# A graph-attention layer on one core: one block of value products a group, the fourth output behind the next queries

## The chip, the core and the metric

The kernel runs on one NeuronCore of a Trainium2 chip. The metric is the device time of one execution in microseconds; before the change it is 617.9 us, the median of three runs (617.75 to 618.24).

## What is computed

There are 64 graphs of 128 nodes with 384 features. Each goes through one attention layer with 12 heads of 32, the adjacency added to the logits, and then a residual and a layer norm:

```python
q = (x @ Wq.T).reshape(B, N, 12, 32)
k = (x @ Wk.T).reshape(B, N, 12, 32)
v = (x @ Wv.T + bv).reshape(B, N, 12, 32)
a = einsum('bnhd,bmhd->bhnm', q, k) * 384**-0.5 + adj[:, None]
a = softmax(where(all(a == 0, -1), -inf, a), -1)   # then nan_to_num
o = einsum('bhnm,bmhd->bnhd', a, v).reshape(B, N, 384)
y = layernorm(x + o @ Wo.T + bo)
```

## The kernel before

The 64 graphs are 16 **groups** of four. Features are cut into three **chunks** c of 128 (four heads each). A **unit** u = 4c + b is one chunk of one graph, so a group has 12 units, u = 0..11. Each engine's order is written out by hand in a function `body(g, ...)`, with semaphores between engines. A body has three **steps** s = 0, 1, 2. Group 0 has its own code; group 1 is written out; groups 2 to 14 are a loop (13 passes of the same code); group 15 and a closing body are written out.

Projections are made exact by splitting each operand in a high and a low part (`xT_hi`, `xT_lo`, `w_hi`, `w_lo`) and adding three products: high times high, low weight times high, high weight times low input. All of one projection's three products of one kind come one after another, so the low part of the input is needed only in the last third.

What each engine does in step s of group g:

- **TensorE** (line in brackets): `scores(g, s)` [793], 32 records of small products that use 32 rows of the array each; a first half (two query/key projections [757] in step 0, three v projections [767] in step 1, three output projections of group g-1 [777] in step 2); `transposes` of the probabilities of the step before [802]; a second half (two query/key projections in step 0, one v and one output projection in step 1, the first two query/key projections of group g+1 in step 2). Ahead of each `scores` stands one `values` [814], the products of probabilities and v for one chunk, 32 records that use 32 columns of the array each: chunk 1 of group g-1 in step 0, chunk 2 of g-1 in step 1, chunk 0 of g in step 2.
- **VectorE (DVE)**: `minus_logits` [466] takes scores from PSUM, adds the negated adjacency and makes the row maxima, four units a step. `absolute_max` [474], `inverse_of_sums` [480] and `masked_inverse` [487] give `row_scale`; 480 and 487 together are `scale_of_rows`. It also writes v to SBUF [505], the low half of the head outputs `oT_lo` [496], the residual y [526], the statistics [535, 540, 544], the normalised rows [547], and `xT_hi` of the next group (`round_xT` [512], three casts, at the end of step 1, ahead of `scale_of_rows` of unit 7).
- **ScalarE (ACT)**: the exponentials [337], four instructions a unit; copies of queries and keys [347], of the transposed probabilities [353] and `oT_hi` [360]. In step 2 its order is exponentials of units 8 and 9, `round_oT`, four copies of transposed probabilities, exponentials of unit 10, copy of the next group's first keys, exponentials of unit 11, copy of its first queries. `scores(g + 1, 0)` waits for this last copy.
- **GpSimd (POOL)**: `scale` [265], which multiplies the probabilities of each unit by `row_scale`, and which `transposes` wait for; bias additions `add_bo` [255] at the head of step 0; `low_xT` [270], three subtractions that make `xT_lo` of the next group, at the head of step 2; the negated adjacency [239]; the inverse deviation [310].
- **SyncE (SP)** issues the loads and stores: the next group's transposed input, its adjacency, the store of group g-2, then the residual input of group g after the last residual of g-1.

PSUM has eight banks: four `ps_scores` (also used by the transposes), one `ps_oT` for `values`, three `ps_proj` for all projections. `QK_BANK`, `V_BANK` and `OUT_BANK` say which projection uses which. `probs_T` is a ring of four units.

The transposes of step s wait for all four `minus_logits` of that step, since both use the `ps_scores` banks:

```python
pe.wait_ge(logits_done, at(g, UNITS, GB * s + GB - 1))
if t := chunk_of(g, s - 1, prev, cur):
    transposes(*t)
second_half(g, s, nxt)
```

Of the kernel before, what the change touches and what calls it, by code (L numbers as in the profile page):

```python
# [17 lines left out]
def graph_attention(nc, x, xT, adj, wqT, wkT, wvT, woT, bv, bo, out):  # L18
# [10 lines left out]
    A_RING, E_RING, PT_RING = 4, 12, 4  # L29
# [4 lines left out]
    with ctx:  # L34
# [56 lines left out]
        V_BANK = (1, 2, 0, 1)  # L91
        OUT_BANK = (2, 0, 1, 2)
# [20 lines left out]
        bo_added = sem("bo_added")  # L113
        qk_product = sem("qk_product")
# [38 lines left out]
        def oT_slot(g, c):  # L153

            return NC + c if c < 2 and known(g, GROUPS - 1) else c

# [11 lines left out]
        def _(sp):  # L168
# [32 lines left out]
            def body(g, prev2, prev, cur, nxt):  # L201
# [19 lines left out]
            def first_group():  # L221
                body(0, prev2=False, prev=False, cur=True, nxt=True)

# [4 lines left out]
        def _(pool):  # L228
# [28 lines left out]
            def add_bo_last(b):  # L257
                if b == 0:
                    pool.wait_ge(x_last_loaded, 16)
                nc.gpsimd.tensor_tensor(x_last[:, b], x_last[:, b], bo_rows[:], ALU.add).then_inc(bo_added, 1)  # L260
# [17 lines left out]

            def first_group():
# [12 lines left out]
            def body(g, prev2, prev, cur, nxt):  # L292
                for s in range(STEPS):
                    if prev and cur and s == 0:
                        for b in range(GB):
                            add_bo(g - 1, b)
                    if cur and not nxt and s == 1:
                        for b in range(GB):
                            add_bo_last(b)
                    if nxt and cur and s == 2:  # L300
                        for kc in range(NC):
                            low_xT(g + 1, kc)
                    for j in range(GB):
# [4 lines left out]
                        if prev and cur and s == 2 and j == 3:  # L308
                            pool.wait_ge(var_eps_done, at(g - 1, 1, 0))
                            nc.gpsimd.tensor_tensor(inv_std[:], var_eps[:], neg_half[:], ALU.pow).then_inc(inv_std_done, 1)  # L310
# [10 lines left out]
        def _(act):  # L321
# [27 lines left out]
            def copy_probs_T(g, u):  # L349
                act.wait_ge(transposed, at(g, UNITS, u))  # L350
                if u % GB == 0 and not (known(g, 0) and u == 0):
                    act.wait_ge(values_done, at(g, STEPS, u // GB - 1))
# [3 lines left out]
            def round_oT(g, c, first):  # L356
# [3 lines left out]
                nc.scalar.copy(oT_hi[:, oT_slot(g, c)], ps_oT[:]).then_inc(oT_hi_done, 1)  # L360
# [43 lines left out]
            def body(g, prev2, prev, cur, nxt):  # L404
                for s in range(STEPS):
                    w = chunk_of(g, s - 2, prev, cur)
                    if w and s < 2 and (prev2 or s):
                        round_oT(*w, first=False)
# [7 lines left out]
                    if w and s == 2:  # L416
                        round_oT(*w, first=False)
# [3 lines left out]
                    if cur:  # L421
                        exp_unit(g, GB * s + 2, prev)
                        if s == 0:
                            copy_qk(g, 4)
                        if s == 2 and nxt:
                            copy_qk(g + 1, 0)
# [9 lines left out]
        def _(dve):  # L436
# [57 lines left out]
            def low_oT(g, c):  # L494
                dve.wait_ge(oT_hi_done, at(g, STEPS, c))
                nc.vector.tensor_tensor(oT_lo[:, oT_slot(g, c)], ps_oT[:], oT_hi[:, oT_slot(g, c)].bitcast(F32), ALU.subtract) \  # L496
# [17 lines left out]
            def first_probs_T(u):  # L514
                dve.wait_ge(transposed, at(0, UNITS, u))
                if u >= GB:
                    dve.wait_ge(values_done, at(0, STEPS, u // GB - 1))
# [10 lines left out]
            def last_residual(g, b, bank):  # L528
                dve.wait_ge(out_product, at(g, GB, b))
                dve.wait_ge(bo_added, at(g, GB, b))  # L530
# [6 lines left out]
            def mean_and_variance(g, b):  # L537
                dve.wait_ge(w_lo_done["q"], 2)
                dve.wait_ge(stats_done, at(g, GB, b))
# [123 lines left out]
            def body(g, prev2, prev, cur, nxt):  # L663
# [3 lines left out]
                for s in range(STEPS):  # L667
# [3 lines left out]
                    w = chunk_of(g, s - 2, prev, cur)  # L671
                    if w and s < 2:
                        low_oT(*w)
                    if cur:
                        logits_waits(g, s)
                    if cur and s < 2 and (prev2 or s):
                        masked_inverse(*((g, GB - 1) if s else (g - 1, UNITS - 1)))
                    if prev and cur and s == 2:
                        residual(g - 1, 0, ps_proj[OUT_BANK[0]])
                    if cur:  # L680
                        for j in range(GB):
                            minus_logits(g, GB * s + j)
                            if j == 1 and s == 0 and not prev2:
                                scale_of_rows(g - 1, UNITS - 1)
                    if cur and s == 1:
                        v_copy(g, 0)
                        v_copy(g, 1)
                    if prev and cur and s == 2:
                        residual(g - 1, 1, ps_proj[OUT_BANK[1]])
                        residual(g - 1, 2, ps_proj[OUT_BANK[2]])  # L690
                    if cur:
                        absolute_max(g, GB * s)
                        scale_of_rows(g, GB * s)
                    if cur and s == 1:
                        v_copy(g, 2)
                    if prev and cur and s == 2:
                        residual(g - 1, 3, ps_proj[OUT_BANK[3]])
                    if cur:
                        absolute_max(g, GB * s + 1)
                        scale_of_rows(g, GB * s + 1)  # L700
                    if w and s == 2:
                        low_oT(*w)
                    if prev and cur and s == 2:
                        for b in range(GB):
                            statistics(g - 1, b, y)
                    if prev2 and s == 0:
# [3 lines left out]
                    if cur:  # L710
                        absolute_max(g, GB * s + 2)
                        absolute_max(g, GB * s + 3)
                    if prev and cur and s == 2:
                        for b in range(GB):
                            mean_and_variance(g - 1, b)
                        var_plus_eps(g - 1, 0, GB, var_eps_done)
                    if cur and s == 1:
                        v_copy(g, 3)
                    if cur:
                        scale_of_rows(g, GB * s + 2)  # L720
                    if nxt and cur and s == 1:
                        for kc in range(NC):
                            round_xT(g + 1, kc)
                    if cur and (s == 0 or s == 2):
                        inverse_of_sums(g, GB * s + 3)
                    if cur and nxt and s == 1:
# [4 lines left out]
        def _(pe):  # L731
# [50 lines left out]
            def scores(g, c, prev):  # L782
                pe.wait_ge(qk_copied, at(g, 2 * NC, 2 * c + 1))
                if known(g, GROUPS - 1) and c == 2:

                    pe.wait_ge(probs_T_done, at(g, UNITS, GB - 1))
# [18 lines left out]
            def values(g, c, very_first):  # L805
# [3 lines left out]
                if not very_first:  # L809
                    pe.wait_ge(oT_lo_done, at(g, STEPS, c - 1))  # L810
                for b in range(GB):
                    for h in range(HC):
                        ch = (c * HC + h) * HD
                        last = pe.matmul(ps_oT[h * HD:(h + 1) * HD, b * N:(b + 1) * N], v[:, b, ch:ch + HD],  # L814
                                         probs_T[:, b, h], start=True, stop=True)
                last.then_inc(values_done, 1)

            def first_half(g, s, outs=(1, 2, 3)):
# [6 lines left out]
                if s == 1:  # L825
                    for b in range(3):
                        pe.wait_ge(qk_copied, at(g, 2 * NC, 3 + b))
# [145 lines left out]
```

## Time and profile before

| | |
|---|---|
| median of three runs | 617.9 us |
| the profiled execution | 618.6 us, its span 616.7 us |
| TensorE matmul, weight load | 605.9 us (98%), 533.7 us (87%) |
| VectorE | 558.5 us (91%) |
| ScalarE | 473.3 us (77%) |
| GpSimd | 372.2 us (60%) |
| granted TensorE clock | 0.998 of full |
| HBM | 72 GB/s over the span |

Busy shares tell only how much an engine has to do. The chain of work that ended last tells which engine set the end, and the timeline of one group tells how much room the others have at each hand-over.

### The profile page before, as it was taken

How to read it: one execution, taken by the hardware profiler on the slowest of the kernel's cores; microseconds unless marked ns; L12 is line 12 of the kernel's file. 1: busy time of each engine (PE TensorE's matmuls, PEld its weight loads, DVE VectorE, ACT ScalarE, POOL GpSimd, SP SyncE). 2: the span in 40 equal slices, each digit the busy share in tenths (PEclk: the TensorE clock that was granted, in tenths of full speed). 3: DMA queues.
4: the chain of work that ended last, by engine and by line, in shares of the span. 5: the costliest groups of instructions: out<-in, count | busy, mean ns of one | idle time of the engine just before them, and what ended most of it. 6: DMA issues, size and time to landing. Idle time of an engine off the chain costs nothing.

```text
span 616.7 us, 19081 instructions
## 1 busy us (share of the span) xinstructions
PE 605.9 (98%) x5882; PEld 533.7 (87%) x5882; DVE 558.5 (91%) x2555; ACT 473.3 (77%) x1876; POOL 372.2 (60%) x392
## 2 busy tenths in 40 slices
PE   8999999999999999999999999999999999999995
PEld 7878989889898988989889798898989889898895
DVE  5997998999899999999999989998999999999997
ACT  3988786887868877787687868878688777877891
POOL 2675674756657467583656747576574665837752
PEclk9999999999999999999999999999999999999999
DMA  8220031311303122031310313113031210313102
GB/s 274 94 70 2 3 119 54 119 51 35 125 10 119 51 95 75 0 119 51 119 51 3 116 51 119 51 42 126 3 119 51 104 66 0 119 51 104 53 2 103
DMA packets 30695, 44.99 MB, mean 73 GB/s; under 512 B 1232, under 2 KB 28368, under 8 KB 30672
## 3 DMA queue, kind: packets, MB, share of 16 engines
q1 hardware_dynamic: 30672, 44.70, 21.0%
q8 instruction: 12, 0.20, 0.1%
q14 instruction: 11, 0.09, 0.1%
HBM read 32.11 MB, written 12.58 MB: 72 GB/s over the span
## 4 chain that ended last, share of the span: by engine, by line
PE 96%; DVE 2%; POOL 1%; issue 1%; ACT 0%; POOLq 0%; DVEq 0%
PE ps_proj L757 31%; PE ps_proj L767 17%; PE ps_proj L777 17%; PE ps_scores L802 14%; PE ps_scores L793 8%; PE ps_oT L814 8%; DVE neg_logits L466 1%; PE ps_scores L868 1%; POOL xT_lo L270 1%; PE ps_proj L737 0%; PE ps_proj L741 0%; PE ps_proj L739 0%; ACT probs L337 0%; ACT q_sb L347 0%; POOL probs L265 0%
## 5 line engine op out<-in xcount | busy, mean ns | idle before, releaser
L337 ACT ACTIVATE probs<-neg_logits,neg_max 128x128 f32<-128x128 f32 x768 | 300.3, 404 | 96.5 <-DVE neg_max L466 96.3
L265 POOL TENSOR_TENSOR probs<-probs,row_scale 128x512 f32<-128x512 f32 x192 | 203.9, 1065 | 218.5 <-DVE row_scale L487 218.1
L466 DVE CUSTOM_DVE_ANT_0 neg_logits<-ps_scores,neg_adj 128x128 f32<-128x128 f32 x768 | 165.9, 286 | 2.1 <-PE ps_scores L793 2.1
L337 ACT ACTIVATION_READ_ACCUMULATOR probs<-neg_logits,neg_max 128x1 f32 x768 | 153.8, 200 | 0.0
L474 DVE TENSOR_REDUCE abs_max<-neg_logits 128x4 f32<-128x512 f32 x192 | 126.2, 677 | 0.0
L353 ACT COPY probs_T<-ps_scores 128x512 f32<-128x512 f32 x188 | 96.4, 601 | 17.9 <-PE ps_scores L802 17.8
L802 PE MATMUL ps_scores<-ident,probs 128*128 128x128 f32 x768 | 91.7, 273 | 0.7 <-DVE neg_max L466 0.7
L802 PEld LDWEIGHTS ps_scores<-ident,probs 128*128 128x128 f32 x768 | 86.5, 141 | 4.4 <-DVE neg_max L466 1.1
L777 PE MATMUL ps_proj<-wo_hi,oT_hi 128*128 128x384 f32 x189 | 65.9, 349 | 0.0
L466 DVE DVE_READ_ACCUMULATOR2_ANT neg_max<- 128x1 f32 x768 | 64.0, 83 | 0.0
L777 PE MATMUL ps_proj<-wo_hi,oT_lo 128*128 128x384 f32 x189 | 64.0, 338 | 0.0
L777 PE MATMUL ps_proj<-wo_lo,oT_hi 128*128 128x384 f32 x189 | 64.0, 338 | 0.0
L255 POOL TENSOR_TENSOR x_rows<-x_rows,bo_rows 128x384 f32<-128x384 f32 x60 | 58.8, 1010 | 0.0
L270 POOL TENSOR_TENSOR xT_lo<-xT_raw,xT_hi 128x512 fp32r<-128x512 f32 x45 | 57.1, 1294 | 0.0
L793 PE MATMUL ps_scores<-k_sb,q_sb 32*128 32x128 f32 x1536 | 56.3, 283 | 0.7 <-ACT q_sb L347 0.7
L793 PEld LDWEIGHTS ps_scores<-k_sb,q_sb 32*128 32x128 f32 x1536 | 47.2, 186 | 10.7 <-issue 9.6
L487 DVE SCALAR_TENSOR_TENSOR row_scale<-abs_max,inv_sum 128x4 f32<-128x4 f32 x192 | 47.2, 246 | 6.3
L814 PEld LDWEIGHTS ps_oT<-probs_T,v 128*32 128x32 f32 x1536 | 39.0, 109 | 15.6 <-issue 14.6
L496 DVE TENSOR_TENSOR oT_lo<-ps_oT,oT_hi 128x512 fp32r<-128x512 f32 x48 | 33.0, 688 | 21.2 <-ACT oT_hi L360 21.2
L814 PE MATMUL ps_oT<-probs_T,v 128*32 128x128 f32 x1536 | 51.9, 276 | 0.2 <-DVE probs_T L518 0.2
L547 DVE TENSOR_SCALAR y<-y,mean_var,inv_std 128x384 f32<-128x384 f32 x60 | 46.1, 827 | 1.1 <-POOL inv_std L310 1.1
L767 PE MATMUL ps_proj<-wv_hi,xT_hi 128*128 128x384 f32 x192 | 46.8, 352 | 0.0
(81 smaller groups left out, 1051.7 us busy)
## 6 DMA issues: line engine op xcount, KB each, us to landing
xT_raw<-in_xT SPq DMA_DIRECT2D x15, 768.0 KB, 5.6
x_rows<-in_x SPq DMA_DIRECT2D x15, 768.0 KB, 4.6
out<-y SPq DMA_DIRECT2D x15, 768.0 KB, 3.6
adj_raw<-in_adj SPq DMA_DIRECT2D x16, 256.0 KB, 3.6
xT_raw<-in_xT SPq DMA_DIRECT2D x3, 256.0 KB, 4.3
x_last<-in_x SPq DMA_DIRECT2D x1, 768.0 KB, 5.9
out<-y_last SPq DMA_DIRECT2D x4, 192.0 KB, 2.0
wv_raw<-in_wvT SPq DMA_DIRECT2D x1, 576.0 KB, 7.5
```

The source lines that it names most:

```text
L265: nc.gpsimd.tensor_tensor(e, e, row_scale[:, u % E_RING].unsqueeze(2).to_broadcast([P, HC, N]), ALU.mult).then_inc(probs_scaled, 1)
L270: nc.gpsimd.tensor_tensor(xT_lo[:, kc], xT_raw[:, kc], xT_hi[:, kc].bitcast(F32), ALU.subtract).then_inc(xT_lo_done, 1)
L337: last = nc.scalar.activation(probs[:, r, h], neg_logits[:, u % A_RING, h], ACT.Exp, scale=-1.0, bias=neg_max[:, r, h:h + 1], accum_out=ex ...
L353: nc.scalar.copy(probs_T[:, u % PT_RING].rearrange("p h n -> p (h n)"), ps_scores[u % GB][:]) \
L466: last = nc.vector.tensor_tensor_reduce(out=neg_logits[:, u % A_RING, h], in0=ps_scores[h][:, b * N:(b + 1) * N], in1=neg_adj[:, b], scale ...
L474: nc.vector.tensor_reduce(abs_max[:, u % E_RING], neg_logits[:, u % A_RING], AX_X, ALU.max, apply_absolute_value=True).then_inc(abs_done, 1)
L757: last = pe.matmul(ps_proj[QK_BANK[i]][:], parts[n][0][:, kc, cols], parts[n][1][:, kc], start=(n == 0 and kc == 0), stop=(n == 2 and kc = ...
L767: last = pe.matmul(ps_proj[V_BANK[b]][:, 0:HID], x_part[:, kc, nodes], w_part[:, kc], start=(n == 0 and kc == 0), stop=(n == 2 and kc == N ...
L777: last = pe.matmul(bank[:, 0:HID], o_part[:, oT_slot(g, kc), nodes], w_part[:, kc], start=(kc == 0 and n == 0), stop=(kc == NC - 1 and n = ...
L793: last = pe.matmul(ps_scores[h][:, nodes], q_sb[head, c, nodes], k_sb[head, c, nodes], start=True, stop=True)
L802: last = pe.transpose(ps_scores[b][:, h * N:(h + 1) * N], probs[:, u % E_RING, h], ident[:])
L814: last = pe.matmul(ps_oT[h * HD:(h + 1) * HD, b * N:(b + 1) * N], v[:, b, ch:ch + HD], probs_T[:, b, h], start=True, stop=True)
```

## The change

Seven edits belong together.

1. In groups 2 to 15 the three `values` of group g-1 come in one block ahead of `scores(g, 1)`. For that `probs_T` keeps 12 units, and chunks 1 and 2 go to the `ps_proj` banks 2 and 1 (`oT_bank`). `round_oT` and `low_oT` are three in a row as well. Groups 0 and 15 keep their values apart.
2. In step 2 TensorE makes output projections 1 and 2, then the first keys of group g+1, then the transposes, then the first queries of g+1, and then output projection 3. Its residual goes to step 0 of the next body, with the statistics, variances, inverse deviation and normalisation of that group behind it.
3. `low_xT` moves from the head of step 2 to step 1, behind `scale` of unit 6 and ahead of `scale` of unit 7.
4. `add_bo` moves from the head of step 0 to the head of step 1, and in the last group the additions for the last group come at the head of step 0, with a semaphore of their own.
5. ScalarE's order in step 2 is: exponentials of units 8, 9, 10, copy of the next first keys, four copies of transposed probabilities, exponentials of unit 11, copy of the next first queries.
6. SyncE issues the load of x for group g-1 in body g, ahead of the store of g-2.
7. The banks of the projections and the waits for them are put to the new order.

The core of the diff:

```diff
-    A_RING, E_RING, PT_RING = 4, 12, 4
+    A_RING, E_RING, PT_RING = 4, 12, 12
...
-        V_BANK = (1, 2, 0, 1)
-        OUT_BANK = (2, 0, 1, 2)
+        V_BANK = (0, 2, 1, 2)
+        OUT_BANK = (0, 1, 2, 2)
...
+        def oT_bank(g, c):
+            return ps_oT if c == 0 or known(g, 0) or known(g, GROUPS - 1) else ps_proj[3 - c]
...
@@ SyncE, body @@
+                if prev2 and cur:
+                    sp.wait_ge(y_done, at(g - 2, GB, GB - 1))
+                    load_x(g - 1)
                 if prev2:
                     store(g - 2)
-                if cur and nxt:
-                    if prev:
-                        sp.wait_ge(y_done, at(g - 1, GB, GB - 1))
-                    load_x(g)
...
@@ GpSimd, body @@
-                    if prev and cur and s == 0:
+                    if prev and cur and s == 1:
                         for b in range(GB):
                             add_bo(g - 1, b)
-                    if cur and not nxt and s == 1:
+                    if cur and not nxt and s == 0:
                         for b in range(GB):
                             add_bo_last(b)
-                    if nxt and cur and s == 2:
-                        for kc in range(NC):
-                            low_xT(g + 1, kc)
                     for j in range(GB):
                         if cur:
                             scale(g, GB * s + j)
+                        if prev2 and cur and s == 0 and j == 0:
+                            inverse_deviation(g - 2)
+                        if cur and nxt and s == 1 and j == 2:
+                            for kc in range(NC):
+                                low_xT(g + 1, kc)
...
@@ ScalarE, body @@
+                    elif prev2 and s == 1:
+                        for c in range(NC):
+                            round_oT(g - 1, c, first=False)
...
+                        if s == 2 and nxt:
+                            exp_unit(g, GB * s + 2, prev)
+                            copy_qk(g + 1, 0)
...
                     if t := chunk_of(g, s - 1, prev, cur):
                         for j in range(GB):
                             copy_probs_T(t[0], GB * t[1] + j)
...
@@ VectorE, body @@
+                    elif prev2 and s == 1:
+                        for c in range(NC):
+                            low_oT(g - 1, c)
...
+                    if s == 0 and prev2:
+                        residual(g - 2, 3, ps_proj[OUT_BANK[3]])
...
@@ TensorE @@
         def values(g, c, very_first):
...
+                one_by_one = known(g, 0) or known(g, GROUPS - 1)
+                if not very_first and (c == 0 or one_by_one):
                     pe.wait_ge(oT_lo_done, at(g, STEPS, c - 1))
+                if c and not one_by_one:
+                    pe.wait_ge(qk_copied, at(g + 1, 2 * NC, 5 - c))
...
         def first_half(g, s, nxt, outs=(1, 2)):
...
-                        pe.wait_ge(*((v_done, at(g, GB, b + 1)) if b < 3 else (y_done, at(g - 1, GB, 0))))
+                        pe.wait_ge(*((v_done, at(g, GB, (0, 2, 3)[b])) if b < 3 else (y_done, at(g - 1, GB, 2))))
...
+                    if nxt:
+                        pe.wait_ge(y_done, at(g - 1, GB, 0))
+                        project_qk(g + 1, 0)
...
         def second_half(g, s, prev2, nxt):
...
                 if s == 2 and nxt:
-                    for i in range(2):
-                        pe.wait_ge(y_done, at(g - 1, GB, 1 + i))
-                        project_qk(g + 1, i)
+                    pe.wait_ge(y_done, at(g - 1, GB, 1))
+                    project_qk(g + 1, 1)
+                    pe.wait_ge(y_done, at(g - 1, GB, 2))
+                    project_out(g - 1, 3, ps_proj[OUT_BANK[3]])
...
@@ TensorE, body @@
-                    if w := chunk_of(g, s - 2, prev, cur):
-                        values(*w, very_first=False)
+                    if known(g, 1) and s < 2:
+                        values(0, s + 1, very_first=False)
+                    elif prev2 and s == 1:
+                        for c in range(STEPS):
+                            values(g - 1, c, very_first=False)
                     scores(g, s, prev)
-                    first_half(g, s)
+                    first_half(g, s, nxt)
```

## Rows read from the trace of the kernel before

**Rows 1.** The page's chain that ended last, shares of the span by engine

```profile
PE 96%; DVE 2%; POOL 1%; issue 1%; ACT 0%; POOLq 0%; DVEq 0%
```

**Rows 2.** Chain that ended last, one group: start us, us, what

```profile
156.09 1.10 PE ps_scores L793 x32
157.19 4.40 PE ps_proj L757 x18
161.59 1.75 PE ps_scores L802 x16
163.34 4.21 PE ps_proj L757 x18
167.54 1.01 PE ps_oT L814 x32
168.56 1.10 PE ps_scores L793 x32
...
180.47 1.10 PE ps_scores L793 x32
...
193.49 1.10 PE ps_scores L793 x32
```

**Rows 3.** Timeline, weight loads of one values and the scores behind it

```profile
155.01 0.81 PEld L814 LDWEIGHTS ps_oT<-probs_T,v 128*32 128x32 f32 x32 [0.36 <-issue]
156.02 0.98 PEld L793 LDWEIGHTS ps_scores<-k_sb,q_sb 32*128 32x128 f32 x32 [0.20 <-issue]
```

**Rows 4.** Timeline, VectorE, end of step 1, head of step 2: start us, us, [idle before]

```profile
179.09 1.94 DVE L512 CAST xT_hi<-xT_raw 128x512 fp32r<-128x512 f32 x3
...
181.90 0.56 DVE L526 TENSOR_TENSOR y<-ps_proj,x_rows 128x384 f32<-128x384 f32 x1 [0.58 <-PE ps_scores L793]
182.37 0.28 DVE L466 CUSTOM_DVE_ANT_0 neg_logits<-ps_scores,neg_adj 128x128 f32<-128x128 f32 x1
```

**Rows 5.** Timeline, GpSimd, the same stretch

```profile
179.16 1.26 POOL L265 TENSOR_TENSOR probs<-probs,row_scale 128x512 f32<-128x512 f32 x1 [1.48 <-DVE row_scale L487]
...
182.39 3.81 POOL L270 TENSOR_TENSOR xT_lo<-xT_raw,xT_hi 128x512 fp32r<-128x512 f32 x3
```

**Rows 6.** Line 512 over the loop: min/median/max ns of one cast

```profile
L512 DVE CAST xT_hi<-xT_raw x42: 414/428/1265, 66.7 to 554.6; 128x512 fp32r<-128x512 f32 x42
```

**Rows 7.** Timeline, VectorE and GpSimd, four normalisations beside two scalings

```profile
163.61 3.17 DVE L547 TENSOR_SCALAR y<-y,mean_var,inv_std 128x384 f32<-128x384 f32 x4
...
163.64 2.15 POOL L265 TENSOR_TENSOR probs<-probs,row_scale 128x512 f32<-128x512 f32 x2
```

**Rows 8.** Timeline, GpSimd and VectorE in group 0

```profile
34.44 3.79 POOL L270 TENSOR_TENSOR xT_lo<-xT_raw,xT_hi 128x512 fp32r<-128x512 f32 x3
...
35.77 1.25 DVE L487 SCALAR_TENSOR_TENSOR row_scale<-abs_max,inv_sum 128x4 f32<-128x4 f32 x1
```

**Rows 9.** Timeline, ScalarE, step 2

```profile
183.33 0.41 ACT L337 ACTIVATE probs<-neg_logits,neg_max 128x128 f32<-128x128 f32 x1 [3.13 <-DVE neg_max L466]
...
186.05 0.39 ACT L337 ACTIVATE probs<-neg_logits,neg_max 128x128 f32<-128x128 f32 x1
...
186.57 0.59 ACT L360 CAST oT_hi<-ps_oT 128x512 fp32r<-128x512 f32 x1
187.06 2.06 ACT L353 COPY probs_T<-ps_scores 128x512 f32<-128x512 f32 x4
...
192.54 0.59 ACT L347 COPY q_sb<-ps_proj 128x512 f32<-128x512 f32 x1
```

**Rows 10.** Chain that ended last, group 0, queries to scores

```profile
11.43 0.59 ACT q_sb L347
...
12.07 1.22 PE ps_scores L793 x32
```

**Rows 11.** Timeline, VectorE and TensorE, last group, residual 2 and output 3

```profile
598.88 0.55 DVE L526 TENSOR_TENSOR y<-ps_proj,x_rows 128x384 f32<-128x384 f32 x1
...
599.02 0.44 PE L777 MATMUL ps_proj<-wo_hi,oT_hi 128*128 128x384 f32 x1
```

More of the change, by code:

```diff
@@ L405, in body @@
                 for s in range(STEPS):
-                    w = chunk_of(g, s - 2, prev, cur)
-                    if w and s < 2 and (prev2 or s):
-                        round_oT(*w, first=False)
+                    if known(g, 1) and s == 1:
+                        round_oT(0, 2, first=False)
+                    elif not cur and s < 2:
+                        round_oT(g - 1, s + 1, first=False)
+                    elif prev2 and s == 1:
+                        for c in range(NC):
+                            round_oT(g - 1, c, first=False)
                     if cur:
@@ L415, in body @@
                             copy_qk(g, 3)
-                    if w and s == 2:
-                        round_oT(*w, first=False)
+                        if s == 2 and nxt:
+                            exp_unit(g, GB * s + 2, prev)
+                            copy_qk(g + 1, 0)
+                        if s == 2 and not nxt:
+                            round_oT(g, 0, first=False)
                     if t := chunk_of(g, s - 1, prev, cur):
@@ L670, in body @@
                         continue
[L671 to L676, printed above, removed]
+                    if known(g, 1) and s < 2:
+                        low_oT(0, s + 1)
+                    elif prev2 and s == 1:
+                        for c in range(NC):
+                            low_oT(g - 1, c)
@@ L677, in body @@
+                    logits_waits(g, s)
+                    if s < 2 and (prev2 or s):
                         masked_inverse(*((g, GB - 1) if s else (g - 1, UNITS - 1)))
-                    if prev and cur and s == 2:
+                    if s == 2:
                         residual(g - 1, 0, ps_proj[OUT_BANK[0]])
[L680 to L684, printed above, removed]
@@ L685, in body @@
-                    if cur and s == 1:
+                    for j in range(GB):
+                        minus_logits(g, GB * s + j)
+                        if j == 1 and s == 0 and not prev2:
+                            scale_of_rows(g - 1, UNITS - 1)
+                    if s == 0 and prev2:
+                        residual(g - 2, 3, ps_proj[OUT_BANK[3]])
+                    if s == 1:
                         v_copy(g, 0)
                         v_copy(g, 1)
-                    if prev and cur and s == 2:
+                    if s == 2:
@@ L701, in body @@
-                    if w and s == 2:
-                        low_oT(*w)
-                    if prev and cur and s == 2:
+                    absolute_max(g, GB * s)
+                    scale_of_rows(g, GB * s)
+                    if s == 0 and prev2:
+                        statistics(g - 2, 3, y)
+                    if s == 1:
+                        v_copy(g, 2)
+                    if s == 0 and prev2:
+                        dve.wait_ge(stats_done, at(g - 2, GB, GB - 1))
+                    absolute_max(g, GB * s + 1)
@@ L704, in body @@
+                    scale_of_rows(g, GB * s + 1)
+                    if s == 0 and prev2:
                         for b in range(GB):
+                            mean_and_variance(g - 2, b, waited=True)
+                        var_plus_eps(g - 2, 0, GB, var_eps_done)
+                    if s == 2:
+                        for b in range(3):
                             statistics(g - 1, b, y)
-                    if prev2 and s == 0:
+                    absolute_max(g, GB * s + 2)
+                    absolute_max(g, GB * s + 3)
@@ L707, in body @@
+                    if s == 1:
+                        v_copy(g, 3)
+                    scale_of_rows(g, GB * s + 2)
+                    if s == 0 and prev2:
                         dve.wait_ge(inv_std_done, at(g - 2, 1, 0))
@@ L709, in body @@
                             normalise(b, y)
[L710 to L721, printed above, removed]
+                    if nxt and s == 1:
                         for kc in range(NC):
                             round_xT(g + 1, kc)
-                    if cur and (s == 0 or s == 2):
+                    if s == 0 or s == 2:
                         inverse_of_sums(g, GB * s + 3)
-                    if cur and nxt and s == 1:
+                    if nxt and s == 1:
                         scale_of_rows(g, GB * s + 3)
@@ L813, in values, with first_half @@
                         ch = (c * HC + h) * HD
-                        last = pe.matmul(ps_oT[h * HD:(h + 1) * HD, b * N:(b + 1) * N], v[:, b, ch:ch + HD],
-                                         probs_T[:, b, h], start=True, stop=True)
+                        last = pe.matmul(oT_bank(g, c)[h * HD:(h + 1) * HD, b * N:(b + 1) * N], v[:, b, ch:ch + HD],
+                                         probs_T[:, GB * c + b, h], start=True, stop=True)
                 last.then_inc(values_done, 1)
-            def first_half(g, s, outs=(1, 2, 3)):
+            def first_half(g, s, nxt, outs=(1, 2)):
                 if s == 0:
@@ L826, in first_half @@
                     for b in range(3):
-                        pe.wait_ge(qk_copied, at(g, 2 * NC, 3 + b))
+                        if b == 0:
+                            pe.wait_ge(qk_copied, at(g, 2 * NC, 5))
+                        else:
+                            pe.wait_ge(oT_lo_done, at(g - 1, STEPS, b))
                         project_v(g, b)
```

80 lines of the change are left out of this document (37 added, 43 removed).

## The prediction

> **What bounds the kernel now.** I read the chain of work that ended last first: 96% of it is TensorE [rows 1]. One group in that chain is `scores` to `scores` of the next group, 156.09 to 193.49, 37.40 us, with no other engine in it [rows 2]. So TensorE sets the pace, and the other engines live in its shadow. What matters is how much shadow, and for that I read one engine at a time at the hand-overs. VectorE, in step 2, stood idle for 0.58 us until the scores came [rows 4]. ScalarE started the exponentials of unit 8 at 183.33, 0.96 us behind the first `minus_logits` of that step, which was at 182.37 [rows 4, 9], and its last piece of the step, the copy of the next group's queries, started at 192.54 and took 0.59 [rows 9]. The scores that wait for it started at 193.49 in the chain. So in a period of 37.4 VectorE has half a microsecond of room there, and ScalarE about a quarter (a copy takes 0.64 to the scores, below). The first record of `scores` starts 0.07 ahead of the chain's piece (156.02 against 156.09) [rows 2, 3]; below I count from first records, so step 1 starts at 168.49 and the period is the same.
>
> **Value products in one block.** Three blocks of 1.01 us each [rows 2] come together. In a block the weight loads run for 0.81 us and then stand 0.20 idle before the scores [rows 3]. A block that follows another of its kind costs between 0.81 (the loads run on) and 1.01 (it pays as before). I take 0.87, near the lower end, since its loads are of one shape: 0.28 us less TensorE work a period, 37.12. Price if wrong: nothing gained, +0.28.
>
> But the block now stands whole between `scores` 0 and `scores` 1 of a body. Before: 1.10 + 4.40 + 1.75 + 4.21 + 1.01 = 12.47 us. After: the same with 1.01 + 2 x 0.87 = 2.75 for the last term, 14.21. From `scores` 1 on, the step's work on VectorE and ScalarE starts 1.74 later against the period's start, and has that much less time until the next group's first scores. So I work out whether it still fits.
>
> **From scores 1 to the first `minus_logits` of step 2.** Nothing in step 1 of VectorE's order is changed up to the three casts, and it is set by hand-overs from TensorE that keep their distance to `scores` 1. So the old times hold as offsets, and I keep the old clock. The casts start at 179.09; their median is 428 ns, the greatest of each three 1265 ns [rows 4, 6]. That one met the POOL scaling of unit 6, 179.16 to 180.42 [rows 5], and ended, at about 180.70, 0.28 after it. The same is seen twice elsewhere: four normalisations took 3.17 us beside two scalings back to back that themselves took 2.15 [rows 7], and a `masked_inverse` that started in the middle of `low_xT` took 1.25 us [rows 8], where one takes 0.16 alone. VectorE's instructions from SBUF to SBUF stand while a GpSimd operation runs, and the two engines take turns.
>
> Before, nothing followed the scaling of unit 6 on GpSimd, and `low_xT` (three of 1.26 to 1.29 us, 3.81 in all) ran from 182.39, beside `minus_logits`, which reads PSUM and isn't held up [rows 5]. Now `low_xT` follows that scaling at once, as its first cast is done by then. The first subtraction runs from about 180.56 (behind the second cast) to 181.85. The third cast, which ended at 181.03 [rows 4], ends at 181.85 + 0.28 = 182.13, 1.10 late. The second subtraction runs from 181.99 to 183.28. The `masked_inverse` of unit 7, which ended at 181.32 (181.90 less 0.58 idle), would start at 182.26, and is held to 183.30: 1.98 late in all. The residual could have started at 181.24 and now starts at 183.22; with 0.47 for it (181.90 to 182.37) `minus_logits` starts at 183.69. That is 15.20 us behind `scores` 1. Nothing else holds it: the new step 2 starts 1.01 earlier than 180.47, as no values stand ahead of it.
>
> The Trainium skill ("SBUF — State Buffer", section "SBUF: two separate sides") says that VectorE and GpSimd share a pair of ports that is locked for a whole instruction, to whichever asks first, while the other fully blocks. It speaks against this edit, and by it the sum is as above, since the subtraction asks before the third cast; were the port shared by bandwidth, the second rival's sum would be nearer.
>
> **From there to the next group's scores.** `minus_logits` to the copy of the queries was 182.37 to 192.54, 10.17 us, all on ScalarE in a fixed order. `round_oT` and the wait before it (186.05 + 0.39 = 186.44 to 187.06) leave that step [rows 9], 0.62 less. The reordering of unit 10 changes no sum. From the start of that copy to the scores it takes 12.07 - 11.43 = 0.64, where the scores wait for it [rows 10]. Together 10.17 - 0.62 + 0.64 = 10.19.
>
> So the period is 14.21 + 15.20 + 10.19 = 39.6, against 37.12 of TensorE work. The transposes of step 2 will wait for `logits_done` first, and `scores` 0 for the copy of the queries next; the two waits share some 2.5 us.
>
> **Other edits.** `add_bo` goes from step 0 to step 1, beside `minus_logits`, which it can't hold; it ends as unit 4's `row_scale` is due. Cost 0; if `masked_inverse` of unit 4 meets its last addition, VectorE loses less than one subtraction of 1.29 us [rows 5], of which the wait for the last v product hides a part. Residual 3, its statistics and the normalisation go to step 0, where they now meet the wait for exponentials of unit 2; VectorE must then be done before `low_oT` and scores 1, which come 1.74 later than before. Cost 0. The three `round_oT` and `low_oT` lie between the block and the scores of step 1: cost 0, and one for one in the period if they're late. SyncE's load of x now waits for residual 3 in step 0 and is needed by `add_bo` only in step 1; behind it in SyncE's queue stands only the store, which waits for the normalisation, later still. Cost 0; if a load were late, `add_bo` and the scaling of unit 4 behind it would be, one for one.
>
> **The sum.** Thirteen loop bodies: 13 x (39.6 - 37.4) = 28.7. Group 1 has no block of three; from its `scores` 1 the rest takes 15.20 + 10.19 = 25.39 where it took 193.49 - 168.56 = 24.93: +0.5. Group 15 has the block but none of the rest: +1.7. In it output 3 must now wait for residual 2, which ended at 598.88 + 0.55 = 599.43, while output 3 started at 599.02 [rows 11]: +0.4. Group 0 keeps its order: 0. Total 31.3. The profiled execution took 618.6 (span 616.7) and would take 649.9; the median of the runs is 0.7 lower, so 649.
>
> **Rivals.** (1) *The plan works and TensorE stays the bound* (faster). Its place is the stretch from `scores` 1 to the copy of the queries; it decides if that stretch is at most 37.12 - 14.21 = 22.9 us, where I have 25.4. Then 13 x -0.28, group 1 -2.0, group 15 +1.7: -3.9, 614. For it speaks that TensorE has 96% of the chain [rows 1]; against it that even with no collision I get 23.4. The Trainium skill ("TensorEngine Tiling (Array Packing)", section "Key Properties") says that a change of tiling mode drains the engine, so fewer changes help; by that alone it would be this case. 0.06. (2) *The casts aren't held up*: `minus_logits` at 181.24 + 0.47 = 181.71, 13.2 behind `scores` 1, period 37.6. 13 x 0.22, group 1 -1.5, +2.1 at the end: +3.5, 621. Against it stand [rows 6 to 8]. 0.08. (3) *VectorE gets the port first after the second cast*: only `masked_inverse` is held, to about 182.0; `minus_logits` at 182.4, period 38.3: 13 x 0.9 - 0.8 + 2.1 = +13, 631. Against it: turns were taken in [rows 7]. 0.12. (4) *My chain* 0.68, with 653 at its upper end, where the value blocks save nothing. Left are 0.05 for something slower still and 0.01 for no difference.
>
> **How the numbers follow.** 649 is that of (4). The range 629 to 655 takes in (3) and (4), 8 in 10, with 2 us beyond each. A measurement of this kernel can tell 0.2%, 1.2 us, from no change. Faster than that: (1) with a little for an error in the chain, 0.07; within it 0.02; slower 0.91.
>
> **What would show it.** The chain should be ScalarE and VectorE to a third or more. A period should be 39.6 us, `scores` 0 to `scores` 1 14.2, and 25.4 from there. `scores` 0 should wait for `q_sb`, the transposes of step 2 for `minus_logits`. Two casts in three, and `masked_inverse` of unit 7, should take over 1.2 us and about 1.0. A period near 37.1 with all in TensorE would make it wrong; so would casts of 0.43 us beside `low_xT`.

## The result and the profile after

The changed kernel takes 650.7 us (650.1 to 650.8, five runs) against 617.9: ratio 1.052, 95% interval 1.051 to 1.053. The profiled execution has a span of 648.7 us. The prediction said 649. Some executions of one kernel below (e5) ran at a lower granted clock than its others and took longer; times and ratios leave those out.

The page's busy times and the chain that ended last, of the changed kernel:

```profile
PE 607.9 (94%) x5882; PEld 533.6 (82%) x5882; DVE 568.6 (88%) x2555; ACT 473.7 (73%) x1876; POOL 378.4 (58%) x392
...
PE 53%; ACT 25%; DVE 12%; issue 8%; POOL 1%; ACTq 1%; DVEq 0%; POOLq 0%
```

Hardly any engine is busier. VectorE's 10 us more are a balance: its casts took 42.5 us in all for 27.2 and `row_scale` 50.7 for 47.2, as these instructions stand longer (below), while the normalisation, in its new place, took 34.8 for 46.1. What changed is the chain. TensorE was 96% of it [rows 1] and is 53%. This is one group's stretch of TensorE's timeline (start us, us, what, and the idle time before it):

```profile
160.96 1.17 PE L809 MATMUL ps_scores<-k_sb,q_sb 32*128 32x128 f32 x32 [1.11 <-ACT q_sb L357]
...
172.41 1.08 PE L834 MATMUL ps_oT<-probs_T,v 128*32 128x128 f32 x32
173.31 1.93 PE L834 MATMUL ps_proj<-probs_T,v 128*32 128x128 f32 x64
175.17 1.17 PE L809 MATMUL ps_scores<-k_sb,q_sb 32*128 32x128 f32 x32
...
193.88 1.96 PE L818 MATMUL ps_scores<-ident,probs 128*128 128x128 f32 x16 [0.98 <-DVE neg_max L483]
...
200.64 0.61 PE L809 MATMUL ps_scores<-k_sb,q_sb 32*128 32x128 f32 x12 [1.12 <-ACT q_sb L357]
```

The last row's window ended in the middle of the scores. The period is 200.64 - 160.96 = 39.68 us, where it was 37.40 [rows 2]. TensorE waits twice in it: 0.98 us at the transposes of step 2 for the last `minus_logits`, 1.12 at `scores` 0 for the copy of the queries. These idle times count from the modelled end of the record before; from start to start the period is 2.65 us longer than the 37.03 that the same order takes without them (e6 below), where the forecast had 2.5. Scores 1 starts at 175.17 (the row of the chain is 0.07 later), 14.21 us behind scores 0.

The end of step 1 and the head of step 2 on VectorE and GpSimd, the rows that answer to [rows 4] and [rows 5]:

```profile
185.70 3.04 DVE L530 CAST xT_hi<-xT_raw 128x512 fp32r<-128x512 f32 x3
...
188.86 1.05 DVE L504 SCALAR_TENSOR_TENSOR row_scale<-abs_max,inv_sum 128x4 f32<-128x4 f32 x1
189.84 0.54 DVE L542 TENSOR_TENSOR y<-ps_proj,x_rows 128x384 f32<-128x384 f32 x1
190.30 0.27 DVE L483 CUSTOM_DVE_ANT_0 neg_logits<-ps_scores,neg_adj 128x128 f32<-128x128 f32 x1
```

```profile
185.77 1.26 POOL L270 TENSOR_TENSOR probs<-probs,row_scale 128x512 f32<-128x512 f32 x1 [1.41 <-DVE row_scale L504]
186.99 4.15 POOL L275 TENSOR_TENSOR xT_lo<-xT_raw,xT_hi 128x512 fp32r<-128x512 f32 x3
```

The three casts take 3.04 us where they took 1.94, and `row_scale` of unit 7 takes 1.05 where 0.16 is its time alone. `minus_logits` starts at 190.30, 15.13 behind scores 1; before it was 13.88 (182.37 less 168.49). Over the whole run the cast's median went from 428 ns [rows 6] to 1264:

```profile
L530 DVE CAST xT_hi<-xT_raw x42: 425/1264/1515, 66.6 to 584.0; 128x512 fp32r<-128x512 f32 x42
```

And ScalarE's timeline from there:

```profile
191.25 0.40 ACT L347 ACTIVATE probs<-neg_logits,neg_max 128x128 f32<-128x128 f32 x1 [4.44 <-DVE neg_max L483]
...
195.89 0.56 ACT L357 COPY k_sb<-ps_proj 128x512 f32<-128x512 f32 x1
196.36 2.02 ACT L364 COPY probs_T<-ps_scores 128x512 f32<-128x512 f32 x4
198.27 0.41 ACT L347 ACTIVATE probs<-neg_logits,neg_max 128x128 f32<-128x128 f32 x1
...
199.82 0.58 ACT L357 COPY q_sb<-ps_proj 128x512 f32<-128x512 f32 x1
```

It idles 4.44 us for `minus_logits` and then runs without a break to the copy at 199.82, 9.52 us behind the first `minus_logits`.

From the start of that copy to the scores that wait for it, it takes 200.64 - 199.82 = 0.82 us, and so, within 0.01, at the head of every pass of the loop. The same hand-over to group 15, whose code stands behind the loop, took 0.63:

```profile
596.63 0.58 ACT L357 COPY q_sb<-ps_proj 128x512 f32<-128x512 f32 x1
...
597.26 0.39 PE L809 MATMUL ps_scores<-k_sb,q_sb 32*128 32x128 f32 x4 [0.93 <-ACT q_sb L357]
```

### The profile page after: what moved, and what is told of

It reads as the page before. It is cut to its first block, busy times and chain, and to the rows that moved or that the text cites. A ratio compares the mean times of both kernels' runs of the same rounds, so it can differ in the third digit from the quotient of the medians.

```text
span 648.7 us, 19061 instructions
## 1 busy us (share of the span) xinstructions
PE 607.9 (94%) x5882; PEld 533.6 (82%) x5882; DVE 568.6 (88%) x2555; ACT 473.7 (73%) x1876; POOL 378.4 (58%) x392
## 4 chain that ended last, share of the span: by engine, by line
PE 53%; ACT 25%; DVE 12%; issue 8%; POOL 1%; ACTq 1%; DVEq 0%; POOLq 0%
PE ps_proj L773 20%; ACT probs L347 16%; PE ps_proj L783 12%; ACT probs_T L364 6%; PE ps_scores L818 6%; DVE xT_hi L530 6%; PE ps_scores L809 5%; PE ps_proj L834 4%; DVE neg_logits L483 3%; PE ps_oT L834 2%; DVE y L542 1%; ACT q_sb L357 1%; ACT k_sb L357 1%; PE ps_proj L793 1%; DVE inv_sum L497 1%
## 5 line engine op out<-in xcount | busy, mean ns | idle before, releaser
L347 ACT ACTIVATION_READ_ACCUMULATOR probs<-neg_logits,neg_max 128x1 f32 x768 | 149.8, 195 | 0.0
L818 PE MATMUL ps_scores<-ident,probs 128*128 128x128 f32 x768 | 92.4, 273 | 14.7 <-DVE neg_max L483 14.7
L504 DVE SCALAR_TENSOR_TENSOR row_scale<-abs_max,inv_sum 128x4 f32<-128x4 f32 x192 | 50.7, 264 | 33.2 <-PE ps_scores L809 27.6
L809 PE MATMUL ps_scores<-k_sb,q_sb 32*128 32x128 f32 x1536 | 56.3, 283 | 16.3 <-ACT q_sb L357 16.3
L483 DVE DVE_READ_ACCUMULATOR2_ANT neg_max<- 128x1 f32 x768 | 62.5, 81 | 0.0
L275 POOL TENSOR_TENSOR xT_lo<-xT_raw,xT_hi 128x512 fp32r<-128x512 f32 x45 | 61.9, 1403 | 0.0
L497 DVE RECIPROCAL inv_sum<-exp_sum 128x4 f32<-128x4 f32 x192 | 32.5, 169 | 20.6 <-ACT probs L347 20.6
L773 PE MATMUL ps_proj<-xT_hi,wk_hi 128*128 128x512 f32 x141 | 44.7, 425 | 0.2 <-ACT xT_hi L378 0.2
L783 PE MATMUL ps_proj<-wv_hi,xT_lo 128*128 128x384 f32 x192 | 43.9, 337 | 0.0
L783 PE MATMUL ps_proj<-wv_lo,xT_hi 128*128 128x384 f32 x192 | 43.8, 337 | 0.0
```

Of the source, the lines that this page charges most:

```text
L275: nc.gpsimd.tensor_tensor(xT_lo[:, kc], xT_raw[:, kc], xT_hi[:, kc].bitcast(F32), ALU.subtract).then_inc(xT_lo_done, 1)
L347: last = nc.scalar.activation(probs[:, r, h], neg_logits[:, u % A_RING, h], ACT.Exp, scale=-1.0, bias=neg_max[:, r, h:h + 1], accum_out=ex ...
L483: last = nc.vector.tensor_tensor_reduce(out=neg_logits[:, u % A_RING, h], in0=ps_scores[h][:, b * N:(b + 1) * N], in1=neg_adj[:, b], scale ...
L773: last = pe.matmul(ps_proj[QK_BANK[i]][:], parts[n][0][:, kc, cols], parts[n][1][:, kc], start=(n == 0 and kc == 0), stop=(n == 2 and kc = ...
L783: last = pe.matmul(ps_proj[V_BANK[b]][:, 0:HID], x_part[:, kc, nodes], w_part[:, kc], start=(n == 0 and kc == 0), stop=(n == 2 and kc == N ...
L809: last = pe.matmul(ps_scores[h][:, nodes], q_sb[head, c, nodes], k_sb[head, c, nodes], start=True, stop=True)
```

## The experiments

The theory: one chain sets the period, from scores 1 over VectorE's step 1 to `minus_logits` of step 2, over ScalarE's step 2 to the copy of the queries. The block stands ahead of it (+1.7 us). In it is what is called the collision here: the casts and `masked_inverse` of unit 7 stand while GpSimd subtracts. ScalarE's order is its tail. The rivals are with each run. All ratios are to the kernel before, run on the same chip beside them.

**e1: low_xT back to the head of step 2.**

```diff
-                        if cur and nxt and s == 1 and j == 2:
-                            for kc in range(NC):
-                                low_xT(g + 1, kc)
...
+                    if nxt and cur and s == 2:        # ahead of the loop over j
+                        for kc in range(NC):
+                            low_xT(g + 1, kc)
```

> The changed kernel with low_xT put back to the head of step 2. Theory: the loss is one chain from scores 1 of a group to the copy of the next group's queries, and 1.4 us of it are casts and masked_inverse of unit 7 standing behind low_xT. Then minus_logits of step 2 starts 13.2 us behind scores 1 and not 15.2, but the last third of the next group's first keys product on TensorE waits some 1.1 us for xT_lo; period 38.3 us where it is 39.7, in all about 631 us. Rival: the delay in step 1 comes from the bias additions or the three low halves there, and low_xT's place is nothing; then it stays at 650 or goes up by TensorE's new wait.

Measured: 629.9 us, ratio 1.019 (1.017 to 1.021). `minus_logits` starts 13.4 us behind scores 1, the period is 38.2, and TensorE's waits name the reason, as expected:

```profile
PE ps_proj L773 <- POOL xT_lo L275: 13.4, 15, 1.0
```

**e2: low_xT too short to hold anything.** From group 2 on it makes 2 of 512 columns; the others keep what group 1 left, so this kernel does not compute the layer.

```diff
-                nc.gpsimd.tensor_tensor(xT_lo[:, kc], xT_raw[:, kc], xT_hi[:, kc].bitcast(F32),
+                cols = slice(0, 512) if known(g, 1) else slice(0, 2)
+                nc.gpsimd.tensor_tensor(xT_lo[:, kc, cols], xT_raw[:, kc, cols], xT_hi[:, kc, cols].bitcast(F32),
```

> The changed kernel, in which low_xT of groups 2 to 15 makes only the first 2 of 512 columns of each chunk (the rest keep what group 1 left). Nothing else is moved. Theory: GpSimd's operation is then too short to hold VectorE, the last two casts and masked_inverse take their usual 0.4 and 0.16 us, minus_logits of step 2 starts 13.2 us behind scores 1, period 37.6 us, about 621 us. Rival: the collision is beside the path; then 645 to 650.

Measured: 626.3 us, ratio 1.013 (1.012 to 1.015). The collision is gone: the casts' time as before, `row_scale` 0.17. VectorE's timeline, the same stretch as above:

```profile
217.96 1.94 DVE L531 CAST xT_hi<-xT_raw 128x512 fp32r<-128x512 f32 x3
...
220.02 0.17 DVE L505 SCALAR_TENSOR_TENSOR row_scale<-abs_max,inv_sum 128x4 f32<-128x4 f32 x1
220.38 0.56 DVE L543 TENSOR_TENSOR y<-ps_proj,x_rows 128x384 f32<-128x384 f32 x1 [0.19 <-issue]
```

So 24 of the 33 us go with it. The other 5 us against the forecast are 0.2 us a period in which VectorE issues nothing ahead of the residual (the 0.19 above; before, the wait for the scores covered it [rows 4]), and 0.15 us more from `minus_logits` to scores 0, the hand-over shown above.

**e3: copy of the queries ahead of the exponentials of unit 11** (ScalarE's body, one call moved up).

> The changed kernel with ScalarE's copy of the next group's first queries ahead of the exponentials of unit 11. Theory: scores 0 waits 1.1 us for that copy and nothing else; with it early TensorE's own work is next, period 38.4 to 38.5 us, about 634 us. Rival: the wait of the transposes for minus_logits is the whole loss and the copy only follows; then what is gained at the copy is lost to the later exponentials of unit 11, and it stays at 648 to 650.

Measured: 634.9 us, ratio 1.028 (1.026 to 1.029); period 38.6. TensorE's waits for `q_sb` fall from 16.3 to 0.7 us, those of the transposes for `minus_logits` stay (14.6 after 14.7):

```profile
PE ps_scores L818 <- DVE neg_max L483: 14.6, 15, 1.0
...
PE ps_scores L809 <- ACT q_sb L357: 0.7, 1, 0.7
```

This link alone takes 16 of the 33 us away; the collision is still there and holds TensorE at the transposes.

**e4: the three casts on ScalarE**, behind the exponentials of unit 7 (the function `next_round_xT` itself is not shown).

```diff
-                    if nxt and s == 1:                # VectorE
-                        for kc in range(NC):
-                            round_xT(g + 1, kc)
...
+                        if s == 1 and nxt:            # ScalarE, behind exp_unit(g, GB * s + 3)
+                            for kc in range(NC):
+                                next_round_xT(g + 1, kc)
```

> The changed kernel with the three casts of the next input (round_xT) on ScalarE, behind the exponentials of unit 7, and no longer on VectorE. Theory: VectorE no longer stands behind low_xT (masked_inverse of unit 7 comes before it), minus_logits starts 12.9 us behind scores 1, low_xT is done 16.1 behind it where the keys product needs it at 16.7; period 37.2 to 37.3 us, 616 to 618 us. Rival: ScalarE, which has 28.7 us of work a period, becomes late with 1.8 us more; then 625 or more.

Measured: 618.7 us, ratio 1.001 (1.000 to 1.002); period 37.44, `minus_logits` 12.9 us behind scores 1. That is 0.7 us above the 616 to 618 expected. What is left over TensorE's work is the wait for `q_sb` (the forecast had 10.19 us from `minus_logits` to scores 0, this run has 10.35):

```profile
PE ps_scores L815 <- ACT q_sb L357: 4.8, 13, 0.7
```

**e6: e3 and e4 together.**

> Casts of the next input on ScalarE (as in e4) and the copy of the next first queries ahead of the exponentials of unit 11 (as in e3) together. Theory: from scores 1 to the next scores 0 only TensorE's own 22.9 us are left, period 37.1 us, all of the block's 0.28 us a period is kept: 613 to 615 us, faster than before. Rival: another wait, at the exponentials of unit 11 or on VectorE, takes the place of the copy; then it stays at 617 to 619.

Measured: 613.5 us, ratio 0.992 (0.991 to 0.994). It beats both kernels. TensorE is the chain again for 93%. One period of the chain that ended last:

```profile
227.03 1.10 PE ps_scores L815 x32
228.13 4.39 PE ps_proj L779 x18
232.52 1.75 PE ps_scores L824 x16
234.27 4.20 PE ps_proj L779 x18
238.47 1.01 PE ps_oT L840 x32
239.48 1.75 PE ps_proj L840 x64
241.22 1.10 PE ps_scores L815 x32
...
264.06 1.10 PE ps_scores L815 x32
```

37.03 us, 0.37 less than in [rows 2]. The block is 1.01 + 1.75 where three blocks apart are 3.03: 0.27 of it. Most of the rest is in the projections of step 2, whose pieces of the chain add up to 9.08 us for 9.15 before.

**e5 and e7: the values apart again**, in the changed kernel and in e6: `values`, `round_oT` and `low_oT` one ahead of each scores as before, all other edits kept.

> The changed kernel with the values of a group one ahead of each scores, as before the change (PSUM bank ps_oT, the low and high halves apart again), all other edits kept. Theory: scores 0 to scores 1 is 12.5 us again and not 14.2; the cast collision stays (minus_logits 15.1 us behind scores 1); round_oT is back in step 2 on ScalarE's path, 0.5 us; period 38.4 to 38.5, about 633 us. Rival: the block's place costs nothing, as the engines have room in step 0; then 650 plus the 3.9 us of TensorE work that come back.

> The kernel of e6 with the values apart as in e5. Theory: TensorE is the bound with or without the block, so this shows what the block alone saves: period 37.4 us, 618 us, 3.5 to 4 us more than e6. Rival: the block saves nothing on TensorE; then both are equal.

Measured: e5 716.9 us, ratio 1.160 (1.157 to 1.163), with three more executions of 727 to 738; e7 715.7, ratio 1.158 (1.156 to 1.159). Both miss by more than 80 us, and not for what they were made to test. ScalarE's timeline in e7, step 2:

```profile
258.39 0.59 ACT L371 CAST oT_hi<-ps_oT 128x512 fp32r<-128x512 f32 x1 [5.97 <-PE ps_proj L794]
```

`round_oT` of chunk 0 of group g overwrites what output 3 of group g-1 reads, and output 3 now comes at the end of the step. ScalarE stands 5.97 us; the exponentials of unit 10, the copy of the keys and those of the probabilities come late, and TensorE waits 4.71 us ahead of the next values. Behind that wait its granted clock is lower as well. First the row of the timeline, then the clock by stretches (busy us of PE, PEld, DVE, ACT, POOL, granted clock, DMA share, GB/s):

```profile
263.06 1.93 PE L835 MATMUL ps_oT<-probs_T,v 128*32 128x128 f32 x32 [4.71 <-ACT probs_T L364]
```

```profile
261.00:265.00 4.00, 1.94 (x36) 1.48 (x36) 1.53 (x6) 3.94 (x13) 1.04 (x1) 0.53 0.00 0
265.00:269.00 4.00, 4.00 (x39) 3.40 (x40) 2.50 (x18) 1.20 (x4) 1.04 (x1) 0.62 0.00 0
```

The values take 1.93 us for 1.08. Of the 7 us by which e7's period (44.4 us) is above the 37.4 expected, the wait is about 4.8 and the slower records behind it 2.3. So the block and the move of output 3 can't be taken apart this way: without the block the move closes a ring of waits. What the block costs by its place is therefore shown by the traces (scores 0 to scores 1: 12.46 and 14.21 us), not by a run without it.

**e8: the next first keys behind the transposes**, ScalarE's order in step 2 as before to fit.

```diff
-                    if nxt:                           # first_half, behind outputs 1 and 2
-                        pe.wait_ge(y_done, at(g - 1, GB, 0))
-                        project_qk(g + 1, 0)
...
+                    pe.wait_ge(y_done, at(g - 1, GB, 0))    # second_half, ahead of project_qk(g + 1, 1)
+                    project_qk(g + 1, 0)
```

> The changed kernel with the next group's first keys behind the transposes of step 2, and ScalarE's order there as before (units 8 and 9, copies, unit 10, keys, unit 11, queries). Theory: the transposes wait for minus_logits 15.1 + 3.4 us behind scores 1 all the same, and 2.1 us more TensorE work now comes behind them: scores 0 is bound by TensorE, 26.4 us behind scores 1, period 40.6, about 663 us; so this edit was a help. Rival: it was part of the loss; then 645 or less.

Measured: 690.7 us, ratio 1.118 (1.116 to 1.120). The edit was a help, by far more than expected. The wait is as forecast (3.32 us at the transposes), but look at what comes behind it, TensorE's timeline and then the clock by stretches, in the columns named above:

```profile
285.57 3.67 PE L816 MATMUL ps_scores<-ident,probs 128*128 128x128 f32 x16 [3.32 <-DVE neg_max L481]
288.90 1.63 PE L771 MATMUL ps_proj<-xT_hi,wk_hi 128*128 128x512 f32 x3
```

```profile
281.00:285.00 4.00, 1.26 (x8) 0.94 (x6) 4.00 (x31) 2.06 (x11) 2.83 (x3) 0.90 0.24 72
285.00:290.00 5.00, 4.43 (x19) 4.24 (x20) 4.93 (x18) 3.61 (x11) 2.57 (x4) 0.50 0.24 100
```

The transposes take 3.67 us and not 1.96: from 285 to 290 the granted clock is 0.50, that is 1.2 GHz. From start to start the transposes and the first two thirds of the keys take 2.6 us more than in the changed kernel, and this group's scores 0 comes 29.0 us behind scores 1 where 26.4 was expected. In the changed kernel, with its two waits of about 1 us, the granted clock is 1.00 throughout such a stretch.

**e9: the kernel before with low_xT a step ahead, nothing else.**

> The kernel before with one edit of the change alone: low_xT behind the scaling of unit 6 and ahead of that of unit 7. Theory: the third cast and masked_inverse of unit 7 stand behind it as in the changed kernel, minus_logits starts 15.1 us behind scores 1 where it was 13.9, the copy of the queries comes 10.2 later and scores 0 is bound by ScalarE, 26.0 us behind scores 1 where it was 24.9: period 38.5 us, 633 us. Rival: with its 0.6 us of idle time on VectorE and the values between, the old order hides it; 618 to 620.

Measured: 631.3 us, ratio 1.021 (1.020 to 1.023); period 38.37, `minus_logits` 15.2 us behind scores 1, scores 0 25.9. The collision alone makes the old kernel slower by 13 us:

```profile
219.76 3.01 DVE L512 CAST xT_hi<-xT_raw 128x512 fp32r<-128x512 f32 x3
...
222.90 1.05 DVE L487 SCALAR_TENSOR_TENSOR row_scale<-abs_max,inv_sum 128x4 f32<-128x4 f32 x1
```

The time came out near the 633 expected, but the wait is another one. The expectation had scores 0 waiting for ScalarE; in the loop nothing on TensorE waits for the queries, and what waits are the transposes:

```profile
PE ps_scores L802 <- DVE neg_max L466: 10.3, 15, 0.7
```

The parts of the loss do not add. The collision alone costs 13.3 us (here), the change without the collision 8.2 (e2), and the two together 32.8. I read this as room that can be used up only once; no run shows it by itself.

**e10 and e11: controls for e6.** The kernel before with both of e6's moves, and with the casts on ScalarE alone.

> The kernel before with the two moves of e6 and nothing of the change: casts of the next input on ScalarE, copy of the next first queries ahead of the exponentials of unit 11. Theory: TensorE is the bound with or without them, period 37.4 us, 617.5 to 618.5 us; what e6 gains over before is the block's and the order's on TensorE. Rival: the gain of e6 is that of the two moves; then 613 to 614 here as well.

> The kernel before with the casts of the next input on ScalarE and nothing else. In e10 TensorE finished the queries just ahead of scores 0, so the copy put first waited for them, the exponentials of unit 11 came behind, and VectorE was late in step 0. Theory: without that move the casts alone cost and bring nothing, as TensorE is the bound and ScalarE has room behind unit 7: period 37.4 us, 617.5 to 618.5 us. Rival: casts off VectorE are themselves the gain of e4 and e6; then 614 to 616.

Measured: e10 627.9 us, ratio 1.016 (1.014 to 1.017), a miss; e11 618.6 us, ratio 1.000 (0.999 to 1.001), as expected. In e10 the copy put first had nothing to copy yet:

```profile
194.25 0.59 ACT L347 COPY q_sb<-ps_proj 128x512 f32<-128x512 f32 x1 [1.40 <-PE ps_proj L763]
```

In the old order TensorE makes the queries last, just ahead of the values and scores 0. The copy waits 1.40 us, the exponentials of unit 11 come after it, and step 0 is late (scores 0 to scores 1 13.13 us for 12.46). In the new order output 3 stands behind the queries, 1.6 us of TensorE work that covers most of the copy: in e6 it waits 0.40 us. So the gain of e6 is that of the change, once its chain has room: the casts alone and both moves together do not give it to the old kernel. The copy's move alone was not run there.

## Why the prediction was right

Each term of the sum against the trace of the changed kernel:

| term | forecast | measured |
|---|---|---|
| scores 0 to scores 1 | 14.21 | 14.21 |
| scores 1 to `minus_logits` of step 2 | 15.20 | 15.13 |
| from there to the copy of the queries | 9.55 | 9.52 |
| start of that copy to scores 0 | 0.64 | 0.82 |
| period, 13 of them | 39.6 (+28.7 in all) | 39.68 (+29.5) |
| group 1 | +0.5 | +0.5 |
| group 15, block | +1.7 | +1.7 |
| last group, output 3 behind residual 2 | +0.4 | +0.4 |

(13 x 2.2 is 28.6, not the 28.7 of the prediction; the 649 stays.)

- **The block** costs 0.87 us for a second and third one, as taken. Its place makes 1.74 us of the 2.28 by which the period grew. The rest is `minus_logits`, 1.25 us later behind scores 1, less the 0.70 by which the way from there to scores 0 became shorter.
- **The collision**: casts and `masked_inverse` were held in turns, as read from [rows 7, 8]. Counted from the start of the casts, the third cast ended at 3.04 us, `masked_inverse` at 4.21, and `minus_logits` started at 4.60, all three as worked out. Two subtractions inside started 0.18 us earlier than taken and took 1.47 us for 1.29, so their ends were right. The 0.07 us between 15.20 and 15.13 lie ahead of the casts, which start 10.53 us behind scores 1 where they were taken at 10.60. e1, e2, e4 and e9 each show this step by itself. The Trainium skill ("SBUF — State Buffer", section "SBUF: two separate sides") states the rule, an exclusive lock for the whole instruction, for a VectorE instruction with two inputs from SBUF or in a mode that uses two ports. The trace agrees: the third cast, 428 ns alone, took 1511, and ended 0.28 us after the subtraction it stood behind. What the rows show is the waiting; the ports are in no row.
- **ScalarE's tail** was mis-sized by 0.15 us a period, 2 us in all, the greatest error of a term. ScalarE's own part was right (9.52 us for 9.55). The error is the hand-over from the copy to the scores: 0.64 was read in group 0 [rows 10], which stands outside the loop; in the loop it is 0.82, and behind it, at group 15, 0.63 again. It is 0.19 of the 0.41 us by which e4's period is above that of e6.
- **Edits taken at nothing** (the bias additions, the residual and normalisation in step 0, three low halves in a row, the load of x) cost nothing that I can find: the period of e6 is TensorE's work alone.
- **The first rival** was wrong for the change as it stands, and right in its sum: with room in the chain it is 613.5, where 614 was given for it. **The second** was e2's case and gave 621 for 626.3, for the two reasons named there. **The third**, with only `masked_inverse` held, fell with the third cast of 1511 ns.

What stays open: why the scores at the head of a loop pass start 0.19 us later behind the copy than outside the loop, and what the block's place costs by a run that changes that alone.

## What to carry to other kernels

A bound engine at 98% says nothing about how much later the others may start: before a block of work is moved ahead of a hand-over, add up the chain behind that hand-over and compare it with what the bound engine has left in the period. An edit that saves 0.3 us on the bound engine paid 1.7 in its place; it only paid back when 2.6 us had been taken out of the chain behind it (scores 1 to scores 0 25.5 us in the changed kernel, 22.8 in e6). And ask of any GpSimd operation that is moved which VectorE instructions from SBUF to SBUF now stand beside it.

## What the runs showed of the hardware

- With back-to-back work from SBUF, VectorE and GpSimd took turns: the third cast waited for one whole subtraction, `masked_inverse` for the next, and a subtraction that followed a waiting cast took 1.47 us for 1.29.
- TensorE's granted clock fell to 0.50 behind a wait of 3.3 us in each period (e8), and was at 0.997 over the run with two waits of about 1 us (the changed kernel). In e8 that made a moderate loss a large one: it came out 28 us above a forecast that took TensorE's times at full clock. In e7 the granted clock was 0.53 from 261 to 265 and 0.62 from there to 269, where a wait of 4.7 us ended at 263.06.
- In the changed kernel, scores at the head of a loop pass started 0.24 us after the end of the copy that they waited for; outside the loop, at groups 0 and 15, it was 0.05 us.
